# Moving the convolution, its fills and the silus of a chunked state-space layer to other places in its loop over tiles

## The edit

In tile t the channels to be convolved are now filled for tile t + 2 (at the tile's end on TensorE, around `chunk_out` of chunk 2) while Z0 and Z1 are still filled for tile t + 1. VectorE's nine taps are spread: one for the second block of channels behind `chunk_in` of chunk 0, two behind `chunk_in` of chunk 1, three for the third block behind chunk 0's state, and one and two for the first block of tile t + 2 around chunk 2's state. The add of OUT into `k_x` moves from the tile's end to behind the next tile's first `chunk_in`. ScalarE does all silus between the exps of chunks 2 and 3, the gate's directly from PSUM, without the two copies. GpSimd's order changes a little. `fill` and the loop (two tiles peeled at either end) follow from this.

```diff
-        ORDER = ("X0", "X1", "BC", "Z0", "Z1", "MS", "OUT")
-        FIRST = ("X0", "X1", "BC", "Z0", "Z1")
+        START = {(-2, "X0"): 0, (-2, "X1"): 1, (-2, "BC"): 2, (-1, "Z0"): 3, (-1, "Z1"): 4, (-1, "X0"): 5, (-1, "X1"): 6,
+                 (-1, "BC"): 7, (0, "Z0"): 8, (0, "Z1"): 9, (0, "X0"): 10, (0, "X1"): 11, (0, "BC"): 12}
+        ORDER = ("Z0", "Z1", "MS", "X0", "X1", "BC", "OUT")
...
             @block.tensor
...
+                def tile(t, k):
+                    before, after_this, after_next = known(t) > 0, known(t) < NT - 1, known(t) < NT - 2
+                    chunk_in(t, k, 0)
+                    if before:
                         chunk_out(t - 1, 1 - k, SUBS - 1)
                     decays(t, k, 1)
-                    if not last:
-                        prepare(t, "X1", r, rk)
-                    chunk_in(t, k, 1, last)
-                    if not last:
-                        prepare(t, "BC", r, rk)
+                    chunk_in(t, k, 1)
                     chunk_out(t, k, 0)
                     decays(t, k, 2)
+                    if after_this:
+                        prepare(t, "Z0", t + 1, 1 - k)
+                    chunk_in(t, k, 2)
+                    if after_this:
+                        prepare(t, "Z1", t + 1, 1 - k)
                     chunk_out(t, k, 1)
                     decays(t, k, 3)
+                    if before:
                         mean_square(t, "MS", t - 1)
+                    chunk_in(t, k, 3)
+                    if after_next:
+                        prepare(t, "X0", t + 2, k)
                     chunk_out(t, k, 2)
+                    if after_next:
+                        prepare(t, "X1", t + 2, k)
+                    if after_this:
+                        decays(t + 1, 1 - k, 0)
+                    if after_next:
+                        prepare(t, "BC", t + 2, k)
+                    if before:
                         project(t, "OUT", t - 1)
-                    if not last:
-                        decays(t + 1, 1 - k, 0)
...
             @block.scalar
...
                 def silus(t, k):
...
+                    def z(n):
+                        act.wait_ge(pre_filled, LEAD + fill(t, f"Z{n}") + 1)
+                        act.wait_ge(gated, LEAD + HALVES * (r - 1))
+                        nc.scalar.activation(gate[k][:, n, :], pre_ps[:], ACT.Silu).then_inc(pre_drained, 1)
+                    z(0)
...
+                    for n in range(HALVES):
+                        act.wait_ge(conv_done, LEAD + CONV * r + n + 1)
+                        nc.scalar.activation(xs[k][:, n, :], conv[:, n, :], ACT.Silu).then_inc(silu_done, 1)
+                    z(1)
                     act.wait_ge(conv_done, LEAD + CONV * (r + 1))
...
-                    for n in range(HALVES):
-                        nc.scalar.activation(gate[k][:, n, :], gate[k][:, n, :], ACT.Silu).then_inc(silu_done, 1)
+                    nc.scalar.preload_act_table_set("natural_log_exp_and_others")
...
+                def tile(t, k):
+                    decays(t, 1)
+                    if before:
+                        squares(t - 1)
+                    decays(t, 2)
+                    if after_this:
+                        silus(t, 1 - k)
+                    decays(t, 3)
+                    if before:
+                        rstds(t, "MS", t - 1)
+                    if after_next:
                         taken(t, "X0", 0)
                         taken(t, "X1", 1)
+                    if after_this:
+                        decays(t + 1, 0)
+                    if after_next:
                         taken(t, "BC", 2)
...
             @block.vector
...
+                def tile(t, k):
                     chunk_in(t, k, 0)
+                    if known(t) > 1:
+                        add(t - 1, "OUT", t - 2)
+                    if after_this:
+                        convolve(t + 1, 1, (1,))
+                    if before:
                         chunk_out(t - 1, 1 - k, SUBS - 1)
                         skip(t, t - 1, 1 - k)
...
                     chunk_in(t, k, 1)
                     dve.wait_ge(state_kept, LEAD + t + 1)
+                    if after_this:
+                        convolve(t + 1, 1, (2, 3))
                     chunk_out(t, k, 0)
-                    if not last:
-                        convolve(t, 0)
-                        convolve(t, 1)
+                    if after_this:
+                        convolve(t + 1, 2, (1, 2, 3))
+                    if after_next:
+                        tail(t + 2)
                     chunk_in(t, k, 2)
-                    if not last:
-                        convolve(t, 2)
                     chunk_out(t, k, 1)
                     chunk_in(t, k, 3)
+                    if after_next:
+                        convolve(t + 2, 0, (1,))
                     chunk_out(t, k, 2)
-                    if not first:
-                        add(t, "OUT", t - 1)
+                    if after_next:
+                        convolve(t + 2, 0, (2, 3))
```

More of the change, by code:

```diff
@@ L1955, in build_ssd @@
     CONV = 3
-    SILUS = 2 * HALVES + 3
+    SILUS = HALVES + 3
     IN = 2 * DI + 2 * NS + HEADS
@@ L2179, in build_ssd, with filled_before, known @@
         prime(nc, (*sems, da_wide_done))
-        ORDER = ("X0", "X1", "BC", "Z0", "Z1", "MS", "OUT")
-        FIRST = ("X0", "X1", "BC", "Z0", "Z1")
+        START = {(-2, "X0"): 0, (-2, "X1"): 1, (-2, "BC"): 2, (-1, "Z0"): 3, (-1, "Z1"): 4, (-1, "X0"): 5, (-1, "X1"): 6,
+                 (-1, "BC"): 7, (0, "Z0"): 8, (0, "Z1"): 9, (0, "X0"): 10, (0, "X1"): 11, (0, "BC"): 12}
+        ORDER = ("Z0", "Z1", "MS", "X0", "X1", "BC", "OUT")
         N = len(ORDER)
         def fill(t, what):
[L2189 to L2193, removed]
+            if isinstance(t, int) and t <= 0:
+                return START[t, what]
+            base = len(START) + (t - 1) * N
+            if isinstance(t, int) and t == NT - 2:
+                return base + {"Z0": 0, "Z1": 1, "MS": 2, "OUT": 3}[what]
             if isinstance(t, int) and t == NT - 1:
-                return base + {"MS": 0, "OUT": 1, "MS_LAST": 2, "OUT_LAST": 3}[what]
+                return base - N + 4 + {"MS": 0, "OUT": 1, "MS_LAST": 2, "OUT_LAST": 3}[what]
             return base + ORDER.index(what)
+        def filled_before(t):
+            if isinstance(t, int) and t == NT - 1:
+                return fill(t, "MS")
+            return fill(t, "Z0")
         def over_tiles(eng, tile):
[L2200 to L2204, removed]
+            tile(0, 0)
+            tile(1, 1)
+            with eng.Fori(0, (NT - 4) // 2) as i:
+                tile(2 * i + 2, 0)
+                tile(2 * i + 3, 1)
+            tile(NT - 2, 0)
+            tile(NT - 1, 1)
+        def known(t):
+            return t if isinstance(t, int) else 2
         with nc.Block() as block:
@@ L2232, in prepare, with loads @@
                     if what == "X0":
-                        pe.wait_ge(xh_loaded[k], 16 * ((r - k) // 2 + 1 if isinstance(r, int) else half_of(r, k) + 1))
+                        pe.wait_ge(xh_loaded[k], 16 * loads(r, k))
                     into_pre(t, what, [(in_w[:, col:col + CH], xh[k][:])])
-                def half_of(r, k):
-                    return turns[0] + (1 if k == 0 else (0 if turn_k[0] == 1 else 1))
-                turns, turn_k = [None], [None]
+                def loads(r, k):
+                    return (r - k) // 2 + 1 if isinstance(r, int) else turns[0] + 3
+                turns = [None]
                 def decays(t, k, u):
@@ L2255, in decays, with chunk_in @@
                                      ).then_inc(seg_done, 1)
-                def chunk_in(t, k, u, last_tile):
+                def chunk_in(t, k, u):
                     c = 4 * t + u
@@ L2261, in chunk_in @@
                     if u == 0:
-                        pe.wait_ge(silu_done, LEAD + SILUS * t + SILUS - HALVES)
+                        pe.wait_ge(silu_done, LEAD + SILUS * (t + 1))
                     pe.wait_ge(cb_done, LEAD + c)
@@ L2303, in project @@
                     into_pre(t, what, [(out_w[:, h, :], y[:, h, :]) for h in range(HALVES)])
-                def tile(t, k, first, last):
-                    r, rk = t + 1, 1 - k
-                    chunk_in(t, k, 0, last)
-                    if not last:
-                        prepare(t, "X0", r, rk)
-                    if not first:
+                def tile(t, k):
+                    before, after_this, after_next = known(t) > 0, known(t) < NT - 1, known(t) < NT - 2
+                    chunk_in(t, k, 0)
+                    if before:
@@ L2312, in tile @@
                         chunk_out(t - 1, 1 - k, SUBS - 1)
                     decays(t, k, 1)
-                    if not last:
-                        prepare(t, "X1", r, rk)
-                    chunk_in(t, k, 1, last)
-                    if not last:
-                        prepare(t, "BC", r, rk)
```

(95 more changed lines are left out.)

1 line of the change is left out of this document (removed).

## The computation

```python
def _mamba3(x, in_proj, conv_w, conv_b, A_log, dt_bias, D, norm_w, out_proj):
    zxbcdt = x @ in_proj                      # 128 -> 256 (z) + 256 (x) + 128 (B, C) + 4 (dt)
    z, xbc, dt = jnp.split(zxbcdt, [D_INNER, D_INNER + CONV_DIM], axis=-1)
    xp = jnp.pad(xbc, ((0, 0), (K - 1, 0), (0, 0)))
    conv = sum((xp[:, i:i + l, :] * conv_w[:, i] for i in range(K))) + conv_b      # K = 4 taps
    xbc = jax.nn.silu(conv)
    xh, Bm, Cm = jnp.split(xbc, [D_INNER, D_INNER + D_STATE], axis=-1)
    dt = jax.nn.softplus(dt + dt_bias)
    A = -jnp.exp(A_log)
    y = _ssd(xh, dt, A, Bm, Cm) + xh * D[None, None, :, None]    # chunks; a state goes from each to the next
    yg = y.reshape(b, l, D_INNER) * jax.nn.silu(z)
    yn = yg * jax.lax.rsqrt(jnp.mean(yg * yg, -1, keepdims=True) + EPS) * norm_w
    return yn @ out_proj
```

## The kernel as it stood

| What | Value |
|---|---|
| median of 3 runs | 9554.56 us (9553.39 to 9560.8) |
| the profiled execution's own time | 9544.3 us, span 9542.6 us |
| busy in the whole span: PE / DVE / ACT / POOL | 84% / 75% / 51% / 52% |
| 7600 to 7800 us (steady forward tiles), busy of 200 us: PE / DVE / ACT / POOL | 171.07 / 144.88 / 116.27 / 118.85 us |
| granted TensorE clock in 7600 to 7800 us | 0.91 |
| DVE in 7400 to 7800 us: one tap (L2467) / state update of one head (L2503) / `mix` (L2492) / add into `k_x` (L2522), mean | 1090 / 279 / 680 / 692 ns |
| DVE: `y` plus skip (L2516), one half / `state` times `keep` (L2534), mean | 744 / 926 ns |
| ACT: a load of a table / copy of a gate half out of PSUM (L2372) / silu of a gate half (L2390), mean | 1283 / 592 / 622 ns |

### Profiler output for the unedited kernel

How to read it: one execution, slowest core, us unless ns; L and a number is a source line. 1 busy time by engine, 2 the same in 40 slices (tenths; PEclk the granted TensorE clock), 3 DMA queues, 4 the chain that set the end, 5 groups by cost and what they waited for, 6 DMA issues and landing times. The chain is left out here.

```text
span 9542.6 us, 115619 instructions
## 1 busy us (share of the span) xinstructions
PE 7974.4 (84%) x26375; PEld 3720.2 (39%) x26503; DVE 7142.4 (75%) x9882; ACT 4845.6 (51%) x8649; POOL 4965.3 (52%) x3150
## 2 busy tenths in 40 slices
PE   4888888888888888876888999997878887888878
PEld 1333333333333333332333444443454445444435
DVE  3999999999999999984658888883147774677741
ACT  3555555555555555552024555555245553555551
POOL 0888888888888888872750000000025554455520
PEclk7999999999999999998998999998979987899989
DMA  2332333233232223221000000000410001000004
GB/s 83 92 94 93 91 91 92 93 93 94 93 94 94 91 91 93 93 91 32 0 35 18 10 1 10 1 1 3 164 56 9 9 8 41 10 9 8 9 3 176
DMA packets 288111, 540.96 MB, mean 57 GB/s; under 512 B 40235, under 2 KB 41847, under 8 KB 283159
## 3 DMA queue, kind: packets, MB, share of 16 engines
q1 hardware_dynamic: 287766, 537.41, 17.8%
HBM read 490.83 MB, written 46.47 MB: 56 GB/s over the span
## 5 line engine op out<-in xcount | busy, mean ns | idle before, releaser
L1071 POOL TENSOR_TENSOR m_seen<-m_state,m_c_wide 128x1024 f32<-128x1024 f32 x1024 | 2409.0, 2358 | 637.5 <-DVE m_state L984 568.6
L752 PE MATMUL m_y_ps<-m_seen,k_ident 128*128 128x512 f32 x4096 | 2139.9, 647 | 6.0 <-POOL m_seen L1071 2.5
L860 ACT ACTIVATE m_fade_ps<-m_dt,m_decay 128x512 f32<-128x512 f32 x2051 | 1396.0, 688 | 1207.0 <-DVE m_state L984 1206.1
L984 DVE TENSOR_TENSOR_SCAN m_state<-m_fade_ps,m_carried,m_driven 128x512 f32<-128x512 f32 x1536 | 1888.7, 1268 | 101.8 <-ACT m_fade_ps L860 101.8
L752 PEld LDWEIGHTS m_y_ps<-m_seen,k_ident 128*128 128x128 f32 x4096 | 820.5, 205 | 888.5 <-issue 773.5
L1530 ACT ACTIVATE at_weight<-at_score_ps,at_below 128x512 f32<-128x512 f32 x1024 | 703.8, 687 | 643.1 <-PE at_score_ps L1468 522.3
L959 DVE TENSOR_TENSOR m_driven<-m_dtu,m_b_ps 128x1024 f32<-128x1024 f32 x768 | 919.9, 1205 | 60.6 <-POOL m_dtu L1046 60.6
L1555 DVE TENSOR_TENSOR at_w_low<-at_weight,at_w_high 128x512 f16<-128x512 f32 x1024 | 727.7, 711 | 35.2
L741 PE MATMUL m_b_ps<-m_bc,m_pick 128*128 128x512 bf16 x642 | 267.0, 416 | 547.7 <-DVE m_driven L959 545.3
L984 DVE TENSOR_TENSOR_SCAN m_state<-m_fade_ps,m_carried,m_pooled 128x512 f32<-128x512 f32 x512 | 633.4, 1268 | 48.1 <-ACT m_fade_ps L860 45.5
L1063 POOL TENSOR_TENSOR m_pooled<-m_dtu,m_b_copy 128x1024 f32<-128x1024 f32 x256 | 603.0, 2356 | 19.2 <-DMA m_b_copy<-rows_dram 18.8
(11 more groups left out here) (512 smaller groups left out, 15168.6 us busy)
## 6 DMA issues: line engine op xcount, KB each, us to landing
m_c_wide<-rows_dram SPq DMA_DIRECT2D x1027, 256.0 KB, 3.1
m_b_copy<-rows_dram SPq DMA_DIRECT2D x257, 256.0 KB, 4.0
f2x_ring<-in_L_ffn_weight SPq DMA_DIRECT2D x32, 1024.0 KB, 6.1
f3x_ring<-in_L_ffn_weight SPq DMA_DIRECT2D x32, 1024.0 KB, 5.5
normed_dram<-ln_normed SPq DMA_DIRECT2D x97, 256.0 KB, 2.0
m_normed<-normed_dram SPq DMA_DIRECT2D x66, 256.0 KB, 3.4
k_x<-in_x SPq DMA_DIRECT2D x8, 1024.0 KB, 12.1
m_again<-normed_dram SPq DMA_DIRECT2D x32, 256.0 KB, 3.4
```

Source lines behind the costliest of these rows:

```text
L752: nc.tensor.matmul(y_ps[h][:], const.ident[:], seen[:, n % AHEAD, h, :], start=False, stop=(n == NS - 1)).then_inc(y_done, 1)
L860: nc.scalar.activation(fade_ps[k % BANKS][:], dt[v][:, h, :], ACT.Exp, scale=decay[:, h, n:n + 1]).then_inc(fade_done, 1)
L984: nc.vector.tensor_tensor_scan(state[:, n % AHEAD, h, :], fade_ps[(2 * n + h) % BANKS][:], source, carried[v][:, h, n:n + 1], ALU.mult, AL ...
L1071: nc.gpsimd.tensor_tensor(seen[:, n % AHEAD, :, :], state[:, n % AHEAD, :, :], c_wide[:, n % AHEAD, :].unsqueeze(1).to_broadcast([CH, HALV ...
```

## Forecast, written ahead of the run

TensorE was taken to set the pace, waiting mostly in the tile's second half. Savings of 0.4 us in the first half and 0.8 in the second, 1.2 us over 64 tiles, about 75 us, gave 9480 us, between 9390 and 9590.

## On the chip

Faster: a run takes 1.7% less time than it did.

The changed kernel takes 9391.76 us (median of 4 runs, 9390.45 to 9393.28); the kernel before took 9553.97 us beside it. The ratio is 0.983, with a 95% interval of 0.9813 to 0.9847: 162 us less, faster clear of the noise, over twice the 75 us that were forecast, and 1.8 us inside the lower end of the stated range.

The account below looks back on a forecast made before the run.

Parts of the forecast that it names:

- the 75 us that were forecast: Whole kernel: 1.2 us less a tile over 64 tiles, about 75 us, giving 9480 us.
- the stated range: Whole kernel: predicted time between 9390 and 9590 us, around 9480 us.
- VectorE would pace the first half: Tile's first half: an add of 0.7 us and a tap of 1.1 us precede the state update; only about 0.4 us shorter.
- the sum for the second half: Tile's second half: 4.5 us less waiting, 3.1 us more fills, 0.6 us of new or remaining waits; 0.8 us less.
- 4.5 us of waits that go: TensorE, mostly second half: breaking up VectorE's tap blocks removes up to 4.5 us of waits a tile.
- 3.1 us more fills: TensorE: three fills of 1.02 us each move from the tile's first half into the second.
- 0.6 us of new waits: Second half: taps before `chunk_in` of chunk 2, Z1 behind table load and silu, mean square behind silus; 0.6 us.
- the three waits: TensorE, each tile: 1.7 us before `seg_ps` of chunk 3, 1.5 before chunk 2's state product, 1.3 before the projection.
- late for the same reason: Projection: its 1.3 us wait comes through GpSimd, said to be late because of VectorE's tap blocks.
- The way to the other side: Chain into `mix`: taps stay 1.44 us, silus delay chunk 3's exps; tile 31.5 us, kernel about 9610; slower: 0.22.

## Review

### Why the prediction was wrong in its size, and what the gain was

**The main cause of the outcome** is a chain through GpSimd that bounded each tile of the kernel before: three late taps on VectorE, then `xdt` of chunk 3, then GpSimd's `xdd`, and only behind that norm (GpSimd's two products of `y` and `rstd`, 2.5 us), although `rstd` had been there for 3 us; then the projection, and behind it the next tile's `decays` and first `chunk_in`. In the kernel before (start, duration, engine, line, operation, idle before):

```profile
7528.44 0.63 ACT L2414 ACTIVATE sf_rstd<-sf_logv 128x512 f32<-128x512 f32 x1
...
7531.02 0.41 DVE L2483 TENSOR_TENSOR sf_xdt<-sf_turn_ps,sf_now 128x256 f32<-128x256 f32 x1
...
7531.51 0.61 POOL L2579 TENSOR_TENSOR sf_xdd<-sf_xdt,sf_now 128x256 f32<-128x256 f32 x1 [2.58 <-DVE sf_xdt L2483]
...
7532.08 2.50 POOL L2625 TENSOR_TENSOR sf_y<-sf_y,sf_rstd 128x512 f32<-128x512 f32 x2
...
7534.71 1.98 PE L2226 MATMUL sf_pre_ps<-sf_y,sf_out_w 128*128 128x512 f32 x4 [0.96 <-POOL sf_y L2625]
```

The change takes the projection off this chain, by norm's new place and by taps that end earlier. Moving norm ahead of `xdd` in the kernel before, with nothing else changed, took it from 9554.5 to 9443.9 us, 110 of the 162 us. That is 1.7 us a tile on the mean: 1.1 us less waiting for norm, and most of the rest, 0.6 us, longer falls of the clock (stretches at half the clock), which stood in 8 of 27 tiles before and in 2 after. It left TensorE's waits for `mix` and for the state as they were (21.9 and 20.4 us in 400, against 22.0 and 19.6). In the changed kernel the two lines can be put back at no cost (9393.8 us), since `xdt` is early there; so the 110 us are norm's share only when it is moved first, and what is shown is that the chain was the bound, which either of two ways removes. The other 52 us come from the fills, the taps, ScalarE's silus without the gate's copies, and the add in their new places together; no run split them further, and how much each gives is not shown. They are not the spread of the taps by itself: with norm moved and the taps spread, but the fills one tile ahead, ScalarE waited 4.3 us a tile for the last taps and TensorE up to 2.2 us for the silus, and the kernel took 9460.8 us, 17 us more than with norm moved alone.

**Direction and mechanism: half right.** The prediction said that TensorE's waits in the second half of a tile would go, and that the taps' blocks lay behind them; they went from 4.5 to 0.5 us a tile. It also said that VectorE would pace the first half, for 0.4 us a tile there. Up to chunk 2 the tile went from 11.73 to 11.38 us on the mean, but that this is the forecast number is luck. In the commonest tile the first half takes 10.74 us, 1.0 us less. In 11 of 27 tiles the changed kernel has a fall of the clock there, behind its new wait for skip and `keep`, and the first half then takes 12.3 us; the forecast had neither.

**The step that failed** is the sum for the second half: 4.5 us of waits that go, 3.1 us more fills, 0.6 us of new waits, 0.8 us less in all. From chunk 2 to the next tile the mean went from 19.49 to 17.41 us, 2.1 us less. Both terms for waits were too small. With products that nobody reads in TensorE's waits, and so at full clock, the second half of the kernel before still took 18.9 us, of which TensorE waited 3.8 us and spent 2.9 us on those products: it had nothing to do for 6.7 us, not 4.5, and part of that had been hidden by products at half the clock. The changed kernel, with the same help, waits 2.7 us there and not 0.6: 1.1 us for the silu of Z0, 0.9 for `mix`, 0.7 for the drain of BC, which wasn't foreseen. So waits gave 4.0 us net, close to the 3.9 us forecast because the two errors cancel, and TensorE's own work grew by 2.7 us and not 3.1: 1.25 us less in the commonest tile. The rest of the 2.1 us is the clock: 0.6 us of longer falls that the kernel before had and the changed one hasn't, and 0.2 us that the tiles with a fall in their first half make up in their second.

Three things stood behind it. First, the three waits were treated as sums of one kind, but they weren't worth the same: with the two waits for VectorE gone alone (taps spread in the kernel before) the kernel gained 26 us, as the wait for GpSimd grew from 1.3 to 3.8 us a tile; with the wait for GpSimd gone alone it gained 110 us. The wait on the chain was the one that paid most, and it looked the smallest, 1.3 us a tile. Second, the prediction called GpSimd "late for the same reason" as VectorE and didn't look at GpSimd's order, in which norm stood behind an operation that it doesn't need. Third, it took the tile as 30.63 us; that was the commonest tile, and the mean was 31.22 us, since every few tiles the granted clock stayed at 0.5 for longer (6.8 or 13.7 us, and not 3.4).

**The clock** was left out of the sum, and in the balance little was lost by it: filling TensorE's waits with products that nobody reads brought the clock from 0.91 and 0.97 to 1.00 and gained 32 us in the kernel before and 26 us in the changed one, so 152 us of difference remain between them at full clock (9517.8 and 9365.8 us). The Trainium skill, in "TensorE: Matmul & The Clock Gate", section "What's actually happening", says that a gate passes either half or all of a 2.4 GHz clock, by how busy the array has been of late; the traces agree, since `seg_ps` takes 1.02 us at full clock and 1.98 us behind a wait of 2.04 us.

**The way to the other side** (taps slowed by GpSimd, silus that delay the exps of chunk 3) did not happen: a tap took 1.04 us on the mean, against 1.09 us before, and TensorE's longest wait for `mix` was 0.9 us. What the forecast feared is there, but was paid before too: over all tiles, a tap with GpSimd busy for over 80% of it took 1.33 us in the kernel before and 1.07 us in the changed one, and one with GpSimd busy for under 10% of it 0.75 and 0.74 us. But the changed order is close to an edge: with its taps put back into blocks it took 9501.5 us, 110 us more. Products that nobody reads took that kernel to 9400.7 us and the changed one to 9365.8 us, so 75 of the 110 us are the clock's and 35 are left at full clock.

### What to carry to other kernels

When several waits of the bottleneck engine stand in a loop, look for the one that grows when time is saved ahead of it, and follow that one back through every engine's own order: it may look the smallest and pay the most (here 1.3 us a tile, which products in the other waits made 2.3 us and earlier taps 3.8 us). Ask of each operation in that chain whether it stands behind something that it doesn't need; exchanging two lines of GpSimd's program in the kernel before was worth two thirds of a rewrite of four engines' orders. And take the mean over many tiles, not one tile of the timeline, as the period.

### What the runs showed of the hardware

The same fall of the clock costs nothing or a lot, by where it lies. In the kernel before, the falls of 3.4 us, in 19 of 27 tiles, were free: with the clock kept at 1.00 the commonest tile was still 30.63 us. In the changed kernel, where it lies behind VectorE's `keep` in the first half of the tile, one of 3.4 us costs 1.0 us (29.37 against 28.38 us), and with the taps in blocks the falls cost 1.8 us a tile (30.70 against 28.87 us). Products that nobody reads, 4 to 11 a tile in waits of 1.3 to 2.1 us, kept the clock at 1.00 (but for two falls in 27 tiles of the kernel before) and made the three kernels, the changed one, the one before and the one in blocks, 26, 32 and 101 us faster.
